# The last four expert tiles returned by products with 0/1 matrices, and other orders at the start and the middle of the expert loop

**Trace summary.** How to read it: one execution, slowest core, us unless ns; L and a number is a source line. 1 busy time by engine, 2 the same in 40 slices (tenths; PEclk the granted TensorE clock), 3 DMA queues, 4 the chain that set the end, 5 groups by cost and what they waited for, 6 DMA issues and landing times.

```text
span 137.2 us, 3589 instructions
## 1 busy us (share of the span) xinstructions
PE 118.1 (86%) x1023; PEld 81.5 (59%) x1023; DVE 97.0 (71%) x273; ACT 90.2 (66%) x385; POOL 92.9 (68%) x163
## 2 busy tenths in 40 slices
PE   5879999999999999999999786998899999995000
PEld 5768634547656556555677554676688877873000
DVE  4956577987799897998998765768276766782013
ACT  0240899999688999899896523755577766764000
POOL 6989897999976299875851671778747655567300
PEclk9999999999999999999999999999999999999655
DMA  2558999199999000010112220113634311511052
GB/s 64 164 171 263 247 219 287 48 400 437 314 294 291 25 0 5 19 58 19 44 52 52 64 77 19 39 44 97 173 77 115 100 39 40 161 44 39 0 153 79
DMA packets 13357, 16.57 MB, mean 121 GB/s; under 512 B 2196, under 2 KB 12056, under 8 KB 13241
## 3 DMA queue, kind: packets, MB, share of 16 engines
q1 hardware_dynamic: 10009, 13.27, 32.4%
q0 software_dynamic: 1632, 2.24, 6.6%
q10 hardware_dynamic: 1696, 0.82, 2.0%
HBM read 13.31 MB, written 9.59 MB: 167 GB/s over the span
## 4 chain that ended last, share of the span: by engine, by line
PE 59%; issue 12%; POOL 10%; DMA 8%; ACT 5%; DVE 3%; SPq 1%; POOLq 0%; ACTq 0%
PE ps_s L1369 12%; PE ps_t L1385 11%; POOL y_lines L678 10%; PE ps_m L1403 6%; PE ps_s L1365 4%; PE ps_t L1551 4%; DMA x_nat<-in_x_dram 3%; DMA w_nat<-y_lines 2%; ACT probs L794 2%; PE ps_s L1526 2%; PE ps_s L1527 2%; PE ps_s L1530 2%; DMA y_lines<-xT,x_tiles 2%; PE ps_s L1496 1%; PE ps_t L1417 1%
## 5 line engine op out<-in xcount | busy, mean ns | idle before, releaser
L794 ACT ACTIVATE probs<-ps_s,neg_max 128x128 f32<-128x128 f32 x128 | 45.9, 429 | 3.1 <-DVE neg_max L920 3.0
L794 ACT ACTIVATION_READ_ACCUMULATOR probs<-ps_s,neg_max 128x1 f32 x128 | 33.5, 269 | 0.0
L678 POOL DMA_INDIRECT y_lines<-w_nat,x_tiles x24 | 23.8, 992 | 12.5 <-issue 8.6
L920 DVE TENSOR_REDUCE neg_max<-ps_s 128x4 f32<-128x512 f32 x32 | 20.8, 684 | 5.9 <-PE ps_s L1369 5.6
L671 POOL DMA_INDIRECT sorted_du<-pay,place_i x16 | 15.7, 984 | 7.9 <-DVE place_i L1041 4.1
L1551 PE MATMUL ps_t<-w_sb,hiddenT 128*128 (+1 forms) x100 | 16.9, 292 | 3.3 <-ACT hiddenT L839 3.1
L1551 PEld LDWEIGHTS ps_t<-w_sb,hiddenT 128*128 128x128 f32 x100 | 13.5, 190 | 9.7 <-issue 7.5
L1369 PE MATMUL ps_s<-k_slot,qT 32*128 32x512 f32 x64 | 18.0, 640 | 0.0
L1385 PE MATMUL ps_t<-ident,probs 128*128 128x128 f32 x128 | 17.7, 279 | 0.0
L928 DVE COPY probsT<-ps_t 128x512 f32<-128x512 f32 x26 | 16.6, 667 | 0.7 <-PE ps_t L1385 0.5
L1149 DVE SCALAR_TENSOR_TENSOR cond_w_sb<-cond_w_sb,ps_s 128x256 f32<-128x256 f32 x25 | 10.4, 417 | 8.1 <-ACT cond_w_sb L832 6.9
(11 more groups left out here) (273 smaller groups left out, 242.7 us busy)
## 6 DMA issues: line engine op xcount, KB each, us to landing
sorted_du<-blank_rows SPq DMA_DIRECT2D x1, 5850.0 KB, 21.8
w_nat<-in_L_ffn_W_dram SPq DMA_DIRECT2D x2, 1024.0 KB, 8.6
x_tiles<-sorted_du SPq DMA_DIRECT2D x25, 65.0 KB, 1.9
w_nat<-y_lines SPq DMA_DIRECT2D x3, 256.0 KB, 3.3
x_nat<-in_x_dram SPq DMA_DIRECT2D x2, 256.0 KB, 3.6
cond_w_sb<-in_L_cond_W_dram SPq DMA_DIRECT2D x6, 64.0 KB, 2.6
y_lines<-w_nat,x_tiles POOLq DMA_INDIRECT x24
out_dram<-x_nat SPq DMA_DIRECT2D x3, 128.0 KB, 1.8
```

The lines of the kernel that those rows point to most:

```text
L678: pool.indirect_dma_start(out=y_lines, out_offset=bass.IndirectOffsetOnAxis(ap=x_tile(t)[:, D:D + 1].bitcast(I32), axis=0), in_=y_tile(t), ...
L794: last = nc.scalar.activation(probs[:, n % 3, i, :], ps_s[z][:, T * i:T * i + T], ACT.Exp, bias=neg_max[:, z, i:i + 1], accum_out=row_sum[ ...
L920: nc.vector.tensor_reduce(neg_max[:, n % 2, QC * i:QC * i + QC], s_bank(n, i).rearrange("i (c j) -> i c j", c=QC), AX, ALU.max, negate=True)\
```

**Starting point.**

| what | value |
|---|---|
| median of three runs | 140.09 us |
| the profiled execution, its own time | 138.9 us |
| its span, first to last instruction | 137.2 us |
| mean granted clock of TensorE | 0.965 |
| busy: PE, DVE, ACT, POOL | 86%, 71%, 66%, 68% of the span |

**Reference program.**

```
x   = x + attention(cond(x, category), ...)             # [8, 128, 128]
du  = zX * lap_x(x) + zY * lap_y(x) + zR * x * (1 - x)
logits = du @ Wg;  the 2 largest of 8, softmax of the two -> weights
for e in range(8):
    u = du @ W1[e];  v = du @ W2[e]
    out = out + (u * sigmoid(u) * v) @ W3[e] * weights[..., e]
x = x + out
```

**Change tried.** Tiles 21 to 24 (`BACK` = 4) are no longer scattered. POOL writes once, early, the numbers 1024, 1026, ... into a row of 512 in every partition (`number_tokens`: the first line of each token of the second half). VectorE takes each row's line number in those tiles with the last bit off (`find_tokens`, step 18) and compares it with that row (`mark_tokens`, steps 19 to 22): for each tile a 128x512 matrix of ones and zeros, kept where attention's keys were. TensorE multiplies each weighed tile by these, four products for a tile, and sums over the four tiles in PSUM (`bring_back`). The lines of pairs 2 and 3 wait for tiles 16 to 20; VectorE adds x and both lines (`add_both_lines`), then the sum from PSUM (`add_last_tiles`). Since some lines of the second half are then written by no scatter, SP fills that half of `y_lines` with zeros early (0.5 MB). The load of pair 3 moves from ScalarE's queue to SP's.

The orders: `SIZES` from 1, 1, 2, 4, 2, 4, 2, 3, 3, 3 to 1, 1, 2, 4, 1, 2, 4, 4, 3, 3, with no turn of a later group before step 8; `positions(3)` at the end of step 1; `expert_down(0)` behind `expert_up(2)`; the loads of the first two experts' numbers ahead of `laplace_tokens(4)`; on ScalarE `round_x(0)` behind the last sequence's terms and `repeat_du(4)` behind `copy_turned(0)`; on VectorE `last_terms` ahead of `rest_of_x(0)`.

```diff
+    BACK = 4
+    SIZES = [1, 1, 2, 4, 1, 2, 4, 4, 3, 3]
...
         def turn_after(g):
-            return first_tile(g) - 2
+            return max(first_tile(g) - 2, FIRST) if g > SECOND else first_tile(g) - 2
...
             if p >= PAIRS // 2:
-                queue.wait_ge(y_out[1], 16 * MORE)
+                queue.wait_ge(y_out[1], 16 * (MORE - BACK))
...
             sp.dma_start(blank_rows..., blank).then_inc(blank_out, 16)
+            sp.dma_start(y_lines[TOPK * HALF * T:LINES, :]..., blank[0:64, 0:1, 0:D].to_broadcast(...)).then_inc(zero_out, 16)
...
             load_line(sp, 2)
+            load_line(sp, 3)
             store(sp, 2)
...
+            def number_tokens():
+                pool.iota(token_i[:, :], pattern=[[TOPK, HALF * T]], base=TOPK * HALF * T, channel_multiplier=0)
+                pool.tensor_copy(token_f[:, :], token_i[:, :])
...
             routing_constants()
+            number_tokens()
...
-            for t in range(TILES):
+            pool.wait_ge(zero_out, 16)
+            for t in range(TILES - BACK):
                 return_tile(t)
...
-            round_x(0)
             first_residual(4)
             last_reaction()
+            round_x(0)
             round_x(1)
...
-            load_line(act, 3)
             store(act, 3)
...
+            def mark_tokens(i):
+                nc.vector.tensor_scalar(to_token[:, i, :], token_f[:, :], even_f[:, i:i + 1], None, ALU.is_equal)
+            def add_both_lines(p):
+                partial = x1 + line[0];  line[0] = partial + line[1]
+            def add_last_tiles(p):
+                result = line[0] + back_bank(p)
...
+                if t == TILES - 7:
+                    find_tokens()
+                if TILES - 6 <= t < TILES - 6 + BACK:
+                    mark_tokens(t - TILES + 6)
                 if t in (TILES - 4, TILES - 2):
                     add_lines((t - TILES + 4) // 2)
...
-            add_lines(2)
-            add_lines(3)
+            add_both_lines(2)
+            add_both_lines(3)
+            add_last_tiles(2)
+            add_last_tiles(3)
...
+            def bring_back(i):
+                t = TILES - BACK + i
+                pe.wait_ge(y_cp, t + 1)
+                pe.wait_ge(to_token_done, i + 1)
+                for p in (2, 3):
+                    for b in range(2):
+                        first = T * (2 * (p - 2) + b)
+                        last = mm(back_bank(p)[:, D * b:D * b + D], to_token[:, i, first:first + T], y_tile(t),
+                                  start=i == 0 and b == 0, stop=i == BACK - 1, skip_group_check=True)
...
+            experts[0] = load_expert(0)
+            experts[1] = load_expert(1)
             laplace_tokens(4)
...
-                    if t == 2:
-                        expert_down(0, experts[0])
-                        positions(3)
...
-                if t > 2:
+                if t >= 2:
                     expert_down(t - 2, experts[t - 2])
...
                     turn_hidden(t - 1)
+                if t - 3 >= TILES - BACK:
+                    bring_back(t - 3 - TILES + BACK)
                 if t == 1:
                     turn_x(2)
+                    positions(3)
...
+            bring_back(BACK - 1)
```

More of the change, by code:

```diff
@@ L73, in adaln_attention_reaction_moe @@
     GROUP = 4
-    SIZES = [1, 1, 2, 4, 2, 4, 2, 3, 3, 3]
+    BACK = 4
+    SIZES = [1, 1, 2, 4, 1, 2, 4, 4, 3, 3]
     GROUPS = len(SIZES)
@@ L134, in adaln_attention_reaction_moe @@
         tile_f = sb("tile_f", [1, MORE, E])
+        token_i = sb("token_i", [T, HALF * T], I32)
+        token_f = sb("token_f", [T, HALF * T])
+        even_i = sb("even_i", [T, BACK], I32)
+        even_f = sb("even_f", [T, BACK])
         proj_wT = sb("proj_wT", [D, 3, 128])
@@ L225, in adaln_attention_reaction_moe @@
         result = x_nat
+        to_token = k_slot[:, 0:BACK, :, :].rearrange("r n b t -> r n (b t)")
         sorted_du = nc.dram_tensor("sorted_du", [ROWS, PAY], F32).ap()
@@ L263, in adaln_attention_reaction_moe @@
         fill_out = sem("fill_out")
+        zero_out = sem("zero_out")
+        c_token = sem("c_token")
+        c_token_f = sem("c_token_f")
+        even_done = sem("even_done")
+        even_cast = sem("even_cast")
+        to_token_done = sem("to_token_done")
+        back_done = sem("back_done")
+        both_done = sem("both_done")
         proj_tr = sem("proj_tr")
@@ L373, in adaln_attention_reaction_moe, with back_bank @@
         y_bank = ps_t[:, 512:640]
+        def back_bank(p):
+            return ps_u if p == 2 else ps_m
         def tail_bank(u):
@@ L483, in _ @@
             sp.dma_start(blank_rows.rearrange("(p j) w -> p j w", p=BLANK_P), blank).then_inc(blank_out, 16)
+            sp.dma_start(y_lines[TOPK * HALF * T:LINES, :].rearrange("(p j) d -> p j d", p=64),
+                         blank[0:64, 0:1, 0:D].to_broadcast([64, TOPK * HALF * T // 64, D])).then_inc(zero_out, 16)
             sp.wait_ge(blank_out, 16)
@@ L488, in _ @@
             sp.wait_ge(fill_out, 16)
+            sp.wait_ge(zero_out, 16)
             sp.wait_ge(rows_known, 1)
@@ L597, in routing_constants @@
                               pattern=[[TOPK * T, B]], base=k, channel_multiplier=TOPK).then_inc(c_lines, 1)
+            def number_tokens():
+                pool.iota(token_i[:, :], pattern=[[TOPK, HALF * T]], base=TOPK * HALF * T, channel_multiplier=0)\
+                    .then_inc(c_token, 1)
+                pool.wait_ge(c_token, 1)
+                pool.tensor_copy(token_f[:, :], token_i[:, :]).then_inc(c_token_f, 1)
             def add_output_bias(half):
@@ L900, in _ @@
                     tanh_tile(t)
-                if t == 1:
-                    repeat_du(4)
                 if t >= 2:
@@ L906, in _ @@
                     copy_turned(t - 1)
+                if t == 1:
+                    repeat_du(4)
                 if t == FIRST:
@@ L1157, in gate_hidden, with find_tokens @@
                     .then_inc(hid_done, 1)
+            def find_tokens():
+                for g in range(group_of(TILES - BACK), GROUPS):
+                    dve.wait_ge(x_in[g], 16 * SIZES[g])
+                nc.vector.tensor_scalar(even_i[:, :], x_tiles[:, TILES - BACK:TILES, D:D + 1].bitcast(I32)
+                                        .rearrange("r n a -> r (n a)"), 2 * NOWHERE - 2, None, ALU.bitwise_and)\
+                    .then_inc(even_done, 1)
+                dve.wait_ge(even_done, 1)
+                nc.vector.tensor_copy(even_f[:, :], even_i[:, :]).then_inc(even_cast, 1)
+            def mark_tokens(i):
+                if i == 0:
+                    dve.wait_ge(even_cast, 1)
+                    dve.wait_ge(c_token_f, 1)
+                nc.vector.tensor_scalar(to_token[:, i, :], token_f[:, :], even_f[:, i:i + 1], None, ALU.is_equal)\
+                    .then_inc(to_token_done, 1)
+            def add_both_lines(p):
+                b = 2 * (p % 2)
+                dve.wait_ge(line_in[p], 16)
+                nc.vector.tensor_tensor(partial[:, b:b + 2, :], x1[:, 2 * p:2 * p + 2, 1:D + 1],
+                                        line[:, b:b + 2, 0, :], ALU.add).then_inc(part_done, 1)
+                dve.wait_ge(part_done, p + 1)
+                nc.vector.tensor_tensor(line[:, b:b + 2, 0, :], partial[:, b:b + 2, :],
+                                        line[:, b:b + 2, 1, :], ALU.add).then_inc(both_done, 1)
+            def add_last_tiles(p):
+                b = 2 * (p % 2)
+                dve.wait_ge(both_done, p - 1)
+                dve.wait_ge(back_done, p - 1)
+                nc.vector.tensor_tensor(result[:, 2 * p:2 * p + 2, :], line[:, b:b + 2, 0, :],
+                                        back_bank(p)[:, 0:2 * D].rearrange("t (b d) -> t b d", b=2), ALU.add)\
+                    .then_inc(res_done, 1)
             def add_lines(p):
@@ L1273, in _ @@
             diffuse(3)
+            last_terms()
             rest_of_x(0)
-            last_terms()
             diffuse_along(4)
@@ L1553, in expert_down @@
                 last.then_inc(y_done, 1)
+            def bring_back(i):
+                t = TILES - BACK + i
+                pe.wait_ge(y_cp, t + 1)
+                pe.wait_ge(to_token_done, i + 1)
+                if i == 0:
+                    pe.wait_ge(place_mul, PAIRS)
+                for p in (2, 3):
[3 more added lines that the diff above has]
+                                  start=i == 0 and b == 0, stop=i == BACK - 1, skip_group_check=True)
+                    if i == BACK - 1:
+                        last.then_inc(back_done, 1)
             def keep_busy(n, bank):
@@ L1667, in _ @@
             turn_x(1)
+            experts[0] = load_expert(0)
+            experts[1] = load_expert(1)
             laplace_tokens(4)
-            experts[0] = load_expert(0)
             expert_up(0, experts[0])
-            experts[1] = load_expert(1)
             transpose_du(3)
```

**Estimate beforehand.** The loop on TensorE to 127, then 10 us of DRAM and adds, bounds it. Span 137.2 - 4.7 (tail) + 0.15 (orders) = 132.65; profiled 134.35, median 135.6; own range 134.8 to 136.3, stated range 134.0 to 137.6.

**After the run.** Faster: a run takes 3.8% less time than it did.

The changed kernel takes 134.12 us (median of four runs, 134.05 to 135.51) against 139.98 for the kernel before (four runs, 138.71 to 140.69): ratio 0.9615, 95% interval 0.9522 to 0.9708. The gain is 5.9 us where 4.5 was forecast. The profiled execution took 134.05 with a span of 132.3; before, these were 138.9 and 137.2.

The account below looks back on a forecast made before the run.

Parts of the forecast that it names:

- From the profiled execution to the median: Median of the kernel before, 140.09, lies 1.2 above its profiled run; the same 4.55 was taken off, giving 135.6.
- Tail, 4.7: End of the kernel: lines 2 and 3 wait only for scatters of tiles 16 to 20; gain 4.7 us.
- Products: 1.04 a `bring_back`: TensorE in the tail: eight passes of 0.13 per `bring_back`, 1.04 us each, 4.2 for all four.
- TensorE's cover: Tail: TensorE's products are done 0.4 us before VectorE's last adds need them.
- Comparisons: 0.45: VectorE, steps 19 to 22: each `mark_tokens` comparison takes 0.45 us, between bounds of 0.16 and 0.74.
- The rival of the lock: Marks on VectorE and POOL's scatters hold each other up: 136.4 for either delay, 137.0 for both; 15%.
- Steps 1 and 2: Early orders: `positions(3)` and all steps to 7 come 1.1 us earlier, bounds 0 to 1.5.
- the feed of `positions(3)`: Steps 1 and 2: earlier input to `positions(3)` put at nothing, at most TensorE's wait of 0.37.
- Steps 8 to 17: New tile groups: TensorE waits for tile 9's remainder; 1.25 us late, with ends 0 and 1.6.
- Ahead of the loop: Zeros on SP take 4 us, hidden under 7.5 of cover; `number_tokens` on POOL costs nothing.
- the rival that they hold up POOL: Zeros push the fill past POOL's wait: 14.3 us of zeros, 6.8 late, 142.4 in all; 10%.
- The rival that the regrouping is free: Steps 8 to 17: the new groups cost nothing, so 134.3 in place of 135.6; 17%.

Follow-up runs that it names:

- experiment 5: The kernel before with ten transposes of the identity, read by nobody, on TensorE in step 2 ahead of `expert_down(0)`; 138.98 us against 139.95.
- Experiments 1: The kernel before with the new orders and tile groups alone, all 25 tiles still through DRAM; 138.62 us against 140.19.
- experiment 2: The changed kernel with the orders and groups of the kernel before, so the tail's change alone; 136.21 us, ratio 0.9715.
- experiment 8: The changed kernel with three tiles brought back by products in place of four; 136.55 us, ratio 0.9734.
- experiment 9: The changed kernel with only the two expert loads moved back behind `laplace_tokens(4)` and `expert_up(0)`; 135.02 us, ratio 0.9687.
- experiment 3: The changed kernel with the tile groups and turn times of the kernel before; 133.41 us, ratio 0.9509.
- 7: The changed kernel with five tiles brought back by products in place of four; 134.33 us, ratio 0.9609.
- kernel 6: The changed kernel with the tile groups of the kernel before and nine transposes of the identity ahead of `positions(3)` in step 1; 132.86 us, ratio 0.9506.
- kernel 11: The changed kernel with the four comparisons three steps earlier, in steps 16 to 19; 135.10 us, ratio 0.9699.
- kernel 12: kernel 6 with five tiles brought back and the comparisons in steps 16 to 20; 132.78 us, ratio 0.9526.

**Why the prediction was right, and where it was off.**

The time came out 1.5 below the forecast of 135.6: inside the stated range of 134.0 to 137.6, by 0.1, and below the forecast's own 134.8 to 136.3. The account of the tail held. That the time still lies inside the wide range is partly luck, since its lower end was set by a rival that did not come true.

- **From the profiled execution to the median: the step that failed.** The prediction put the median 1.2 above the profiled run and carried that difference over. On the trace's own clock its sum was 134.35; the profiled execution took 134.05. The remaining 1.2 was no constant of measuring: experiment 5 takes 1.0 of it away by filling one wait of TensorE. Experiments 1 and 2 point to the clock, falling after 84 us in most runs of before, which no trace of before shows. The early orders shorten the idle time: in 76 to 84 us TensorE is busy for 6.5 us (3.43 and 3.09), was 5.6 (2.93 and 2.69), and by the mean clocks the fall is in one run of four. They make it rarer and do not end it: with the same early orders experiment 8 has it in the profiled run and, by the clocks, in two more of its four. The Trainium skill (TensorE: Matmul & The Clock Gate, "Part 1: The HAM clock gate (the "warmup" mystery)") has two clock levels and a gate that recent activity releases. The trace of experiment 2 agrees, with 0.50 and 1.00.
- **Tail, 4.7: measured 4.5** between the traces, and 4.15 in experiment 2 less its fall. Two sizes inside it were off and nearly cancel. The scatter's 2.11 in the earlier trace rows was that of a last tile with nothing beside it; tile 20's took 2.96. VectorE was done with `add_lines(1)` at 123.31, not 124.0, so store 1's issue ended at 123.72, not 124.4. What releases the loads was therefore the landing, not SP's queue. The loads landed at 127.1 and 128.3 (127.6 and 128.0 forecast), and the last add ended at 129.9 (130.1).
- **Products: 1.04 a `bring_back`, measured 0.90.** The 0.13 a pass came from the busy time of four weight loads in the earlier trace rows; back to back four passes follow each other every 0.445 (123.15, 123.60, 124.05). TensorE's cover is 1.2, not 0.4: its products end at 128.0, 1.2 before VectorE first needs them at 129.16.
- **Comparisons: 0.45, measured 0.48.** The rival of the lock falls for the comparisons: the one at 121.26 ran inside a scatter's issue (121.22 to 122.20) in 0.48, and the other three, which start outside one, took the same. It is not refuted for VectorE as a whole: the cast of experiment 9 took 0.42 in place of 0.17. The comparison's 0.48 is against what the Trainium skill (SBUF — State Buffer, "Who interferes with whom") would give if the comparison used the shared ports; no run shows whether it does.
- **Steps 1 and 2: 1.1, measured 1.65** (1.82 at tile 7, less 0.17 that was there before the loop). The mis-sized term is the feed of `positions(3)`, put at nothing with a cap of 0.37: `chosen_b` came at 82.09, 0.75 earlier than in the earlier trace rows. The cap was wrong because TensorE's own earlier work moved up too: `expert_up(0)` started at 78.40, was 79.22. Where the cast is held, `chosen_b` comes at 82.3 to 82.5 and the gain is some 0.3 smaller.
- **Steps 8 to 17: 1.25 late, measured 1.45** between the traces of before and after, 1.37 between the lowest runs of experiment 3 and the changed kernel, and 0.7 to 1.5 over all traces. The place was right, the split was not: 0.53 is a wait for the rounding, which the sum did not have.
- **Ahead of the loop: nothing, as measured.** The zeros took 7.1 rather than 4, but delayed the fill by 0.8 only, since the fill, issued behind them, does not wait for their landing; the rival that they hold up POOL had counted their full time. The rival that the regrouping is free is refuted by experiment 3 and the traces, though its 134.3 is nearer to the time than the forecast; a near hit of the number is no evidence for a cause.

**What to carry to other kernels.**

When the median of a kernel stands a percent above its profiled run, ask what the profiled run did not have. Look at each run's granted clock, find the idle stretches of TensorE, and fill one with products that nobody reads: if the median falls, that wait was the cause, the clock the likely way, and an edit nearby may earn more than its trace shows. A trip through DRAM at the end of a loop can be replaced for its last few tiles by products in idle TensorE time; here four and five came out the same, where the remaining trip and the products end nearly together, and three was slower. A regrouping that moves a wait onto the critical engine is to be timed by itself, as here it cost about 1 us that the rest of the change hid.

**What was not expected of the hardware.**

- TensorE's clock fell from 1.00 to 0.50 at 85 us after waits of no more than 1.3 us each, and stayed there for about 3 us of full work (experiment 2). By tile 7 that cost 0.8 us there, and 1.3 in experiment 8 against 7 (92.95, was 91.64). By the mean clocks, runs of one kernel differ in whether they have it.
- An indirect scatter took 2.1 us from issue to landing with nothing beside it, and longer where the last one was issued in the middle of the loop's end: 2.42 with three tiles brought back, 2.65 in kernel 6, 2.96 in the changed kernel, 3.37 in kernel 11, 3.54 in kernel 2, and by SP's wait some 4.3 in kernel 12. Store 0 ahead of it varied from 1.9 to 4.1. No run here separates the causes.
- A cast of 128x4 on VectorE took 0.42 us in place of 0.17 when it started half a microsecond into a scatter's issue on POOL, and ended with that issue, in eight of ten traces; comparisons of 128x512 that started 0.04 into an issue took 0.48, as outside one. What decides between the two is open.
